# Expert layer in rounds of 3 gathered and 2 dense positions, with an undivided lay-out and weighted one-hot rows made on ScalarE

**Profiler page.** One profiled execution on the slowest core, in us unless ns is written; L12 is line 12 of the kernel. 1 busy time (PEld: TensorE's weight loads), 2 busy tenths in 40 slices (PEclk: granted clock), 3 DMA queues, 4 the chain that ended last, 5 costly groups with the idle time before them and its releaser, 6 DMA issues.

```text
span 9537.9 us, 199805 instructions
## 1 busy us (share of the span) xinstructions
PE 7290.6 (76%) x59987; PEld 6846.4 (72%) x59987; DVE 6518.2 (68%) x33094; ACT 4572.8 (48%) x13754; POOL 6323.7 (66%) x6332
## 2 busy tenths in 40 slices
PE   8975777877777877877877877877877787787773
PEld 8953767767767767777777777776776776776763
DVE  4577677677677677667667767767767767767763
ACT  2242544544544544554554554454454454455442
POOL 0054777777776776776776776776676677677777
PEclk9997888878888888888888888888888888888886
DMA  5522656656655655655655665665665665565653
GB/s 182 165 91 81 206 168 203 204 167 194 212 169 190 210 172 185 207 181 177 209 187 170 211 192 164 207 200 165 200 207 165 194 213 167 189 213 170 193 174 99
DMA packets 599441, 1729.48 MB, mean 181 GB/s; under 512 B 132148, under 2 KB 175800, under 8 KB 598200
## 3 DMA queue, kind: packets, MB, share of 16 engines
q0 software_dynamic: 294912, 805.70, 27.9%
q1 hardware_dynamic: 251712, 876.85, 27.7%
q10 hardware_dynamic: 51688, 33.67, 1.2%
HBM read 1678.47 MB, written 18.61 MB: 178 GB/s over the span
## 4 chain that ended last, share of the span: by engine, by line
PE 49%; DVE 25%; issue 7%; ACT 6%; POOL 2%; DVEq 0%; DMA 0%; ACTq 0%; POOLq 0%
PE ps L1168 13%; PE ps L1197 11%; PE ps L1207 9%; PE ps L1183 9%; DVE big L1376 6%; DVE scratch L1363 4%; DVE big L1397 4%; PE ps L1151 4%; DVE scratch L1278 3%; PE ps L1141 3%; POOL big L988 2%; DVE scratch L1273 2%; ACT scratch L1061 2%; ACT scratch L1005 1%; ACT scratch L1078 1%
## 5 line engine op out<-in xcount | busy, mean ns | idle before, releaser
L988 POOL DMA_INDIRECT big<-in_table,scratch x6144 | 6132.4, 998 | 2523.4 <-issue 2000.5
L1183 PE MATMUL ps<-scratch 64*128 64x128 f32 x11776 | 1222.3, 367 | 1092.0 <-DVE big L1376 1071.1
L1207 PE MATMUL ps<-big,scratch 128*128 128x128 f32 x12288 | 1776.4, 306 | 219.4 <-ACT scratch L1078 123.5
L1183 PEld LDWEIGHTS ps<-scratch 64*128 64x128 f32 x11776 | 1056.5, 263 | 1227.0 <-issue 1205.4
L1078 ACT ACTIVATE scratch<-ident,scratch 128x128 f32<-128x128 f32 x6144 | 1873.6, 390 | 40.4 <-PE ps L1207 27.7
L1376 DVE TENSOR_TENSOR big<-big,ps 128x512 f32<-128x512 f32 x1472 | 942.0, 681 | 1376.7 <-PE ps L1183 1376.7
L1207 PEld LDWEIGHTS ps<-big,scratch 128*128 128x128 f32 x12288 | 1675.2, 219 | 277.0 <-ACT scratch L1078 122.3
L1061 ACT ACTIVATE scratch<-scratch 128x128 f32<-128x128 f32 x2944 | 930.0, 390 | 1739.7 <-DVE scratch L1363 1739.7
L1168 PE MATMUL ps<-scratch,big 128*128 128x128 f32 x11776 | 1478.3, 283 | 171.2 <-ACT big L1053 87.9
L1168 PEld LDWEIGHTS ps<-scratch,big 128*128 128x128 f32 x11776 | 1399.7, 195 | 226.0 <-ACT big L1053 123.5
L1397 DVE CUSTOM_DVE_ANT_0 big<-big,scratch 128x128 f32<-128x128 f32 x6144 | 1366.7, 285 | 176.2 <-DMA big<-in_table,scratch 174.8
(11 more groups left out here) (107 smaller groups left out, 5945.0 us busy)
## 6 DMA issues: line engine op xcount, KB each, us to landing
big<-in_down_t SPq DMA_DIRECT2D x736, 512.0 KB
big<-in_up_t SPq DMA_DIRECT2D x736, 512.0 KB
big<-in_table,scratch POOLq DMA_INDIRECT x6144
big<-in_x SPq DMA_DIRECT2D x168, 448.0 KB, 3.9
scratch<-hmid ACTq DMA_DIRECT2D x188, 64.0 KB, 2.0
out_h<-scratch ACTq DMA_DIRECT2D x142, 64.0 KB, 1.6
big<-scratch SPq DMA_DIRECT2D x35, 256.0 KB, 2.3
scratch<-big SPq DMA_DIRECT2D x35, 256.0 KB, 2.3
```

What stands on the lines that cost most here:

```text
L988: pool.indirect_dma_start(out=rows[:, k, :], out_offset=None, in_=table, in_offset=bass.IndirectOffsetOnAxis(ap=experts[w.buf][:, k:k + 1] ...
L1183: last = pe.matmul(work_ps[(2 * c + side) % G_BANKS][:, i, :], hot1[c % HOT_BUFS][part, i * EXP:(i + 1) * EXP], hot2[c % HOT_BUFS][part, i ...
L1207: last = pe.matmul(up_ps, diag[:, i * P:(i + 1) * P], rows[:, head * TOPK + k, D:ROW], start=(head == 0 and k == 0), stop=(head == HEADS - ...
```

**Timings so far.**

- median of 3 runs: 9537.69 us (9531.83 to 9540.96)
- profiled execution: 9539.8 us, span 9537.9 us
- mean granted clock of TensorE: 0.853
- TensorE busy: 7290.6 us (76%)
- VectorE busy: 6518.2 us (68%)
- GpSimd busy: 6323.7 us (66%)
- ScalarE busy: 4572.8 us (48%)
- DMA: 1729.48 MB, mean 181 GB/s
- chain that ended last: PE 49%, DVE 25%, issue 7%, ACT 6%

**Task.**

```python
sub_scores = jnp.einsum('nhcf,hcef->nhce', qh, keys)      # 8 heads, 2 halves, 128 keys
s, idx = jax.lax.top_k(sub_scores, K)                     # K = 8
all_scores = (s[:, :, 0, :, None] + s[:, :, 1, None, :]).reshape(-1, H, K * K)
all_idx = (idx[:, :, 0, :, None] * E + idx[:, :, 1, None, :]).reshape(-1, H, K * K)
best_s, best_pos = jax.lax.top_k(all_scores, K)
indices = jnp.take_along_axis(all_idx, best_pos, axis=-1) # of 128 * 128 experts
x = jnp.einsum('nd,nhkd->nhk', q_tok, w_down_embed[indices])
vals = jax.nn.gelu(x) * jax.nn.softmax(best_s, axis=-1)
out = jnp.einsum('nhk,nhkd->nd', vals, w_up_embed[indices])
```

**Change tried.** Rounds have 3 gathered and 2 dense positions: 28 rounds and 2 gathered positions at the end, so 86 gathered and 56 dense positions instead of 96 and 46. A dense position is spread over 12 head steps, the down pass over steps 0 to 5, the up pass over steps 6 to 11, and all 16 items of the lay-out stand in the second half of step 5. VectorE makes only the first one-hot row; ScalarE makes the weighted second one by itself, as the absolute distance of the column from the expert's number, then relu(w - w * distance), four instructions each per item. The number and weight tables stay in PSUM or in smaller copies, and dense inputs are loaded and prepared at other steps.

```diff
-GATHERED, DENSE = 4, 2
+GATHERED, DENSE = 3, 2
-PLACE_1, PLACE_2 = (2, 3, 5, 6), (3, 5, 6, 8)
-DENSE_PREPARED = {1: (4, 5, 1), 3: (7, 10, 2)}
-DENSE_LOADED = {0: (2, 5), 2: (5, 10)}
+PLACE_1, PLACE_2 = (2, 4, 5), (4, 5, 7)
+DENSE_PREPARED = {0: (3, 4, 1), 2: (6, 8, 2)}
+DENSE_LOADED = {1: (4, 8), 2: (7, 9)}
...
-UP_AT = {10: 3, 11: 3, 12: 3, 13: 3, 14: 2, 15: 2}
+UP_AT = {6: 3, 7: 3, 8: 3, 9: 3, 10: 2, 11: 2}
-LAY_AT = [12] * 2 + [13] * 2 + [14] * 2 + [15] * 2 + [16] * 2 + [17] * 2 + [18] * 2 + [19] * 2
-FIRST_HOT_AT = 11
+LAY_AT = [11] * ITEMS
+FIRST_HOT_AT = 9
+WEIGHTS_TAKEN = {0: 0, HEADS: 1}
...
-            def scale_hot(w, c):
-                act.wait_ge(hot_made, w.d * ITEMS + (c + 1))
+            def weighted_hot(w, c):
+                if c == 0:
+                    act.wait_ge(coef_made, w.d + 1)
+                if c >= HOT_BUFS:
+                    act.wait_ge(g_made, w.d * (2 * ITEMS) + 2 * (c - HOT_BUFS + 1))
+                hot = [hot2[c % HOT_BUFS][:, i * EXP:(i + 1) * EXP] for i in range(HOT)]
                 for i in range(HOT):
                     t = c * HOT + i
-                    hot = hot2[c % HOT_BUFS][:, i * EXP:(i + 1) * EXP]
-                    last = nc.scalar.activation(hot, hot, ACT.Copy, scale=coef[:, 2, t:t + 1])
+                    last = nc.scalar.activation(hot[i], m.count[:, :], ACT.Abs, bias=minus_e2[:, t:t + 1])
+                last.then_inc(distances, 1)
+                act.wait_ge(distances, w.d * ITEMS + (c + 1))
+                for i in range(HOT):
+                    t = c * HOT + i
+                    last = nc.scalar.activation(hot[i], hot[i], ACT.Relu, bias=pair_weight[:, t:t + 1],
+                                                scale=minus_weight[:, t:t + 1])
                 last.then_inc(hot_scaled, 1)
...
             def lay_out(w, c):
 
+                pe.wait_ge(hot_made, w.d * ITEMS + (c + 1))
                 pe.wait_ge(hot_scaled, w.d * ITEMS + (c + 1))
...
             def make_hot(w, c):
 
-                if c == 0:
-                    dve.wait_ge(coef_made, w.d + 1)
-                c_buf = c % HOT_BUFS
-                for hot, row in ((hot1, 0), (hot2, 1)):
-                    last = dve.tensor_tensor(blocks_of(hot[c_buf], HOT), bcast_mid(m.count[:, :], HOT),
-                                             bcast_last(coef[:, row, c * HOT:(c + 1) * HOT], EXP), ALU.is_equal)
-                last.then_inc(hot_made, 1)
+                dve.tensor_tensor(blocks_of(hot1[c % HOT_BUFS], HOT), bcast_mid(m.count[:, :], HOT),
+                                  bcast_last(split_ps[:, 0, c * HOT:(c + 1) * HOT], EXP),
+                                  ALU.is_equal).then_inc(hot_made, 1)
...
-                dve.tensor_tensor(hits, bcast_last(top_no, N_CAND), bcast_mid(m.count[:, 0:N_CAND], HEADS * TOPK),
+                dve.tensor_tensor(hits, bcast_last(top_no, N_CAND), bcast_mid(rank_ps, HEADS * TOPK),
                                   ALU.is_equal).then_inc(keys_step, 1)
```

More of the change, by code:

```diff
@@ L881, in build_experts @@
         rows_in = [ctx.enter_context(nc.semaphore(f"g_rows_in{h}")) for h in range(HEADS)]
-        (split_step, split_made, split_turned, coef_made, hot_made, hot_scaled, g_made, v_done, s_made,
+        (split_step, split_made, split_turned, coef_made, hot_made, distances, hot_scaled, g_made, v_done, s_made,
          s_taken, up_used, dense_read) = new_semaphores(
-            nc, ctx, "d", "split_step split_made split_turned coef_made hot_made hot_scaled g_made v_done s_made "
+            nc, ctx, "d", "split_step split_made split_turned coef_made hot_made distances hot_scaled g_made v_done s_made "
             "s_taken up_used dense_read")
@@ L915, in build_experts @@
         cand = take(HEADS * N_CAND)
-        cand_expert = take(HEADS * N_CAND)
         top = take(HEADS * TOPK)
@@ L938, in build_experts @@
         e2_no = take(HEADS * TOPK, U32)
-        split = take(3 * P).rearrange("p (c n k) -> p c n k", c=3, n=2)
-        coef = take(3 * P // 2).rearrange("p (c t) -> p c t", c=3)
+        split = take(3 * P // 2).rearrange("p (c k) -> p c k", c=3)
+        pair_weight, minus_weight, minus_e2 = (take(P // 2) for _ in range(3))
         hot1 = [take(HOT * EXP) for _ in range(HOT_BUFS)]
         hot2 = [take(HOT * EXP) for _ in range(HOT_BUFS)]
-        x_ps = m.ps[:, 0, 0:P]
-        split_ps = m.ps[:, 0, P:4 * P].rearrange("p (c t) -> p c t", c=3)
+        split_ps = m.ps[:, 0, 0:3 * P // 2].rearrange("p (c t) -> p c t", c=3)
+        rank_ps = m.ps[:, 0, 3 * P // 2:3 * P // 2 + N_CAND]
+        cand_expert = m.ps[:, 0, 2 * P:2 * P + HEADS * N_CAND]
+        x_ps = m.ps[:, 1, 3 * P:4 * P]
         q_ps = m.ps[:, 1, :].rearrange("p (h i) -> p h i", i=P)
@@ L1093, in run @@
                     for c in hot_ahead(w, 2 * at):
-                        scale_hot(w, c)
+                        weighted_hot(w, c)
                     tanh(w, head)
@@ L1112, in _ @@
                 copy_turned(q, to)
+                if q == 1:
+                    act.dma_start(dense_h, hmid[:, GATHERED + 1, :]).then_inc(dense_in, 16)
                 bias_queries(q, 0)
@@ L1133, in turn @@
                 pe.wait_ge(xn_made, q + 1)
+                if not (isinstance(q, int) and q == 0):
+                    pe.wait_ge(q_biased, q * 2)
                 pe.transpose(x_ps, xn[b], m.ident[:, :]).then_inc(x_turned, 1)
@@ L1157, in turn_split @@
                 for i in range(3):
-                    last = pe.transpose(split_ps[:, i, :], split[:, i].rearrange("p n k -> p (n k)"), m.ident[:, :])
+                    for side in range(2):
+                        part = slice(P // 2 * side, P // 2 * (side + 1))
+                        last = pe.matmul(split_ps[part, i, :], split[:, i, :], m.ident[:, part], start=True, stop=True)
                 last.then_inc(split_turned, 1)
@@ L1345, in split_pairs, with take_weights @@
                 dve.wait_ge(split_step, r * 3 + 3)
[L1346 to L1355, removed]
-            def make_hot(w, c):
-                if c == 0:
-                    dve.wait_ge(coef_made, w.d + 1)
-                c_buf = c % HOT_BUFS
-                for hot, row in ((hot1, 0), (hot2, 1)):
-                    last = dve.tensor_tensor(blocks_of(hot[c_buf], HOT), bcast_mid(m.count[:, :], HOT),
-                                             bcast_last(coef[:, row, c * HOT:(c + 1) * HOT], EXP), ALU.is_equal)
-                last.then_inc(hot_made, 1)
+                dve.tensor_copy(split[:, 0], e1_no)
+                dve.tensor_copy(split[:, 1], e2_no)
+                dve.tensor_copy(split[:, 2], weight[GATHERED]).then_inc(split_made, 1)
+            def take_weights(d):
+                dve.wait_ge(split_turned, d + 1)
+                dve.tensor_copy(pair_weight, split_ps[:, 2, :])
+                dve.tensor_scalar(minus_weight, split_ps[:, 2, :], -1.0, None, ALU.mult)
+                dve.tensor_scalar(minus_e2, split_ps[:, 1, :], -1.0, None, ALU.mult).then_inc(coef_made, 1)
+            def make_hot(w, c):
+                dve.tensor_tensor(blocks_of(hot1[c % HOT_BUFS], HOT), bcast_mid(m.count[:, :], HOT),
+                                  bcast_last(split_ps[:, 0, c * HOT:(c + 1) * HOT], EXP),
+                                  ALU.is_equal).then_inc(hot_made, 1)
             def weigh_values(w, c):
@@ L1432, in run @@
                     preparations = w.preparations(head)
-                    if w.dense and at % DENSE_STEPS == 0:
-                        take_coef(w)
+                    if w.dense and at in WEIGHTS_TAKEN:
+                        take_weights(w.r * DENSE + WEIGHTS_TAKEN[at])
                     for q, phase, is_dense, pos, b, r in preparations:
@@ L1461, in run @@
                         add_dense(w.d)
+            dve.tensor_copy(rank_ps, m.count[:, 0:N_CAND])
             dve.wait_ge(h_in[0], 16)
@@ L1484 @@
 BIG = 36864
-SCRATCH = 12600
+SCRATCH = 11600
 def build(nc, x, txt, tok_wT, tok_b, cls, pos, wq, wk, wv, wr, alpha, beta, ffn_wqT, ffn_bq, keysT, table,
```

**Forecast.** Dense periods were taken to set the time, the shorter lay-out against ten more periods: 109 us of passes and about 40 us of lay-out make 149 us, 56 make 8344 us, plus 1014 us gives 9358; predicted 9360 us, range 9100 to 9680.

**Effect.** The edit cost 7.4% of the run time.

| | before | after |
|---|---|---|
| median of the runs | 9539.33 us | 10247.72 us |
| ratio | | 1.0743, 95% interval 1.0724 to 1.0761 |
| profiled span | 9537.9 us | 10252.8 us |
| mean granted clock of TensorE | 0.853 | 0.833 |
| dense periods, length of one | 46, 180.2 us | 56, 163.9 us |

The change made the kernel slower by 7.4%. The period is worked out from the starts of the very first and the very last matmul of the lay-outs: after, they lie at 1011.8 and 10068.3 us, which is 55 periods and one lay-out of 42 us apart; before, at 1005.6 and 9184.8 us, 45 periods and one lay-out of 72 us. The rest is the span less all periods. All ratios are between fast runs; one execution of the kernel with the rows made later in their step took 12407.72 us at a granted clock of 0.659 and is left out of its ratio.

The account below looks back on a forecast made before the run.

Parts of the forecast that it names:

- The sum's form: Whole kernel: 56 dense periods of 149 us are 8344 us, plus 1014 us of the rest, against 46 periods before.
- break-even at a period of 152 us: Dense period after the change: at 152 us the kernel would take as long as before; 149 us was forecast.
- The lay-out of about 40 us: Score grid lay-out without head steps: thirteen items at ScalarE's 2.7 us are 35 us, with first and last about 40.
- the hand-overs of 0.1 us: ScalarE's part of a lay-out item: two hand-overs estimated at 0.1 us each, within about 2.7 us an item.
- The passes of 109 us: Two table passes of a dense period: 32 chunks and twelve head steps kept, 109 us against 106 before.
- 3 us for preparations: Table passes: 2.5 preparations where about two lay before, taking the passes from 106 to 109 us.
- three items are ready ahead: Start of the lay-out: three items already made, leaving thirteen at 2.7 us, 35 us.
- The strongest way to be slower: Passes: ScalarE's evictions and VectorE's packed preparations stretch them to 116 us, period 156, total 9750 us; slower had chance 0.30.
- The rest of the program: Everything outside the dense periods: 1174 us before, 1014 us after, with two of four tail positions gone.
- The period before, 181.8 us: Dense period of the kernel before: 22 periods counted over 4000 us, 181.8 us each, 46 of them 8363 us.

**Why the prediction was wrong.**

The forecast was 9360 us, 1.9% faster; the kernel took 10247.72 us, 7.4% slower. The main cause: the round of three gathered and two dense positions adds ten dense periods, and two waits that the forecast did not have made a period 163.9 us long, where by the forecast's sum it had to be under 152 us to pay for them. One is the wait for a position's input, which is loaded one head step before its use; the other is TensorE's wait for ScalarE while that makes the weighted rows of three items ahead of the lay-out. With the input loaded two head steps earlier the kernel took 9946.02 us. With these rows left out as well (work that a whole kernel has to do somewhere) it took 9481.16 us, 0.6% under the 9537 us of the kernel before, with a period of 149.5 us. The other parts of the change are no loss: with the undivided lay-out and ScalarE's rows in rounds of four and two (the up pass spread over ten head steps) the kernel took 9216.09 us, 3.4% under the kernel before.

- **The sum's form was right.** It set 56 shorter periods against 46 longer ones and put break-even at a period of 152 us. A period of 149.5 us came out just faster than before, one of 158.2 us 4.3% slower, one of 163.9 us 7.4% slower.
- **The lay-out of about 40 us was right in size, in part by luck.** It took 41.2 and 43.0 us. The forecast let ScalarE's eight instructions an item, 2.7 us, set the pace (the hand-overs of 0.1 us in it came from no row). They take 2.85 us and do set it in the first steps of one lay-out. But with VectorE making both one-hot rows and ScalarE only the scaling, a step stayed at 2.91 us: 2.10 us of TensorE, 0.68 us of a product, 0.14 us of hand-over. TensorE does the 16 matmul records of an item in 1.21 us at the start of the lay-out and in 2.10 us once the granted clock has fallen to 0.50. The fall was not in the forecast; that it made this path about as long as ScalarE's is chance.
- **The passes of 109 us are the step that failed.** They took 122 us. I counted TensorE's chunks and head steps and added 3 us for preparations; that count was not short, as with both waits away the passes took about 105 us (149.5 us less a lay-out of 45). What the forecast put at nothing is what ScalarE and the loads have to do at which head step.
  - *The input's load.* A round of three has three input buffers, and one comes free only when its position is stored. The load is issued in head step 4 and used in head step 5 of the same position; with four buffers the use came one position later. VectorE waited 943.9 us for inputs before 84 normalisations, 11.2 us each on average, and TensorE 587.0 us for the normalisations. Loading two head steps earlier took the wait to 1.4 us and the time to 9946.02 us: 302 us less, 5.7 us of a period.
  - *The rows of three items made ahead.* The forecast had "three items are ready ahead" for nothing. ScalarE makes them in one stretch of 8.6 us near the end of the down pass, where TensorE waits for its evictions and biases; in one such stretch TensorE did nothing for 5 us while ScalarE was busy for 4.97. Leaving them out, on top of the early load, took 465 us off: 8.6 us in each of 54 periods, as much as their length. TensorE's waits for ScalarE's evictions and biases fell by 448 us with it. Making the rows later in the same head step gained only 36 us, so that order within the step did not win their time back; the mean granted clock fell to 0.817 there, from 0.833, and where the wait went is not shown. With VectorE making both rows and ScalarE half of its part the kernel took 10130.87 us, 117 us less.
- **The strongest way to be slower was named too small.** It had ScalarE and VectorE stretch the passes to 116 us, for 9750 us. ScalarE did stretch them, but by the rows in front of its evictions rather than by the evictions themselves; the late load was not in it.
- **The rest of the program was set 60 us too low,** 1014 us for 1074. The period before, 181.8 us by counting products in a stretch of 4000 us, is 180.2 us from the first lay-out to the last, and the 46 times 1.6 us belong to the rest.

Together: 302 and 465 us are 767 of the 888 us between forecast and time, and 60 us are the rest of the program; the last 61 us stay open.

The Trainium skill's page "ScalarE: Activation LUTs", section "What ACT_TABLE_LOAD costs", gives about 280 ns and 0.833 ns an element for an activation with one per-partition operand, and about 93 ns more for a second. The trace agrees: 387 ns for the distance, which has a bias, and 482 ns for the relu, which has a bias and a scale. The plain scaling of the old kernel, with one, took 390 ns, which is why the doubled part is dearer than twice the old one.

**What to carry to other kernels.**

A shorter round is not only a ratio of work: it also takes a buffer out of every ring that is counted by the round, so follow each load from the step that issues it to the step that needs it before pricing the round. Work made "ahead" is free only where its engine is not being waited for; look at what the engine owes to others in that very stretch, not at its busy share (ScalarE was busy 61% of the span). When a change bundles a schedule and a new way to compute, run the halves apart: here the new way to compute, in the old round with a wider up pass, was worth 3.4%.

**What the runs showed of the hardware.**

In the kernel after, a load of 64 KB took 6.14 and 5.74 us to land where the DMA share was 0.90 (5055 to 5060 us) and 1.00 (5185 to 5190 us), and 2.11 us where it was 0.40 (5270 to 5275 us). That the other transfers are the reason is argued from these three loads; no run changed them alone. The Trainium skill's page "DMA: Bandwidth & Descriptors", section "Anatomy of one DMA — SWDGE (gpsimd) path", fits 2.0 us and the bytes over 436e3 for a DMA of GpSimd's path, an estimate of 2.15 us for 64 KB. The load here is issued by ScalarE; its 2.11 us is near that, and among full transfers the measured 5.74 and 6.14 us decide.

In an undivided lay-out TensorE and VectorE take turns, and the granted clock falls to half within it: it was 1.00 from 5120 to 5125 us and 0.50 in the stretches from 5130 to 5165 us, with TensorE busy for 28.19 us in the whole 41 us. Half is 1.2 of 2.4 GHz, the two levels that the Trainium skill's page "TensorE: Matmul & The Clock Gate" names in "What's actually happening", and the 16 matmul records of an item went from 1.21 to 2.10 us. These lay-outs, at 41.2 and 43.0 us, were still about 30 us shorter than the divided one of 72 us, which had four head steps inside it.
